# Cross-attention of a decoder layer: the two groups of transposes of the probabilities placed together behind the third query product

## What was changed

On TensorE, the first group of transposes moves from ahead of the third query product (`queries(it + 2, 2)`) to behind it, next to the second group. On VectorE, the rotation of that product moves ahead of the first group's low part. Nothing else differs, in the order of the other engines or in the waits.

```diff
@@ tensor, rest()
                     output(it, 0)
                     queries(it + 2, 1)
                     output(it, 1)
+                    queries(it + 2, 2)
                     turn(it + 1, 0)
-                    queries(it + 2, 2)
                     turn(it + 1, 1)
                     queries(it + 2, 3)
                     if it == 0:
@@ vector, rest()
                     invert(it + 1)
                     rotate(it + 2, 1)
                     add(it, 1)
+                    rotate(it + 2, 2)
                     turned_lo(it + 1, 0)
-                    rotate(it + 2, 2)
                     turned_lo(it + 1, 1)
                     rotate(it + 2, 3)
                     if it == 0:
```

## The program it belongs to

```python
q = (query @ Wq).reshape(nb, q_len, H, D).transpose(0, 2, 1, 3)
k = (key @ Wk).reshape(nb, q_len, KVH, D).transpose(0, 2, 1, 3)
v = (value @ Wv).reshape(nb, q_len, KVH, D).transpose(0, 2, 1, 3)
q = q * cos + _rotate_half(q) * sin
k = k * cos + _rotate_half(k) * sin
scores = jnp.einsum('bhqd,bhkd->bhqk', q, k) / jnp.sqrt(jnp.float32(D))
scores = jnp.where(mask == 0, jnp.float32(-1000000000.0), scores)
attn = jax.nn.softmax(scores, axis=-1)
x = jnp.einsum('bhqk,bhkd->bhqd', attn, v)
return x.transpose(0, 2, 1, 3).reshape(nb, q_len, H * D) @ Wo
```

## Baseline

| | |
|---|---|
| median of 3 runs | 1434.88 us (1432.6 to 1436.09) |
| the profiled execution's own time | 1437.98 us |
| its span | 1436.2 us |
| granted TensorE clock | 0.992 of full speed |
| TensorE matmul busy (PE) | 1398.4 us, 97% of the span |
| VectorE busy (DVE) | 1021.6 us, 71% |
| GpSimd busy (POOL) | 529.2 us, 37% |
| ScalarE busy (ACT) | 432.5 us, 30% |

### Its profile

How to read it: one execution, slowest core, us unless ns; L and a number is a source line. 1 busy time by engine, 2 the same in 40 slices (tenths; PEclk the granted TensorE clock), 3 DMA queues, 4 the chain that set the end, 5 groups by cost and what they waited for, 6 DMA issues and landing times.

```text
span 1436.2 us, 27963 instructions
## 1 busy us (share of the span) xinstructions
PE 1398.4 (97%) x11616; PEld 1157.3 (81%) x11616; DVE 1021.6 (71%) x1470; ACT 432.5 (30%) x733; POOL 529.2 (37%) x459
## 2 busy tenths in 40 slices
PE   7999999999997889999999999999999999999999
PEld 5788888788886678888888888888888888888787
DVE  3655552788889977777777777767767767778754
ACT  4211133555667333123123123122122122121421
POOL 4322220334443534344344344344344344342231
PEclk9999999999999989999999999999999999999999
DMA  8565330000005102011011011012011012003011
GB/s 248 158 213 167 125 96 8 2 17 25 10 3 148 30 16 75 30 45 46 30 45 51 25 45 59 16 45 60 15 46 59 16 45 60 16 16 115 1 59 59
DMA packets 79116, 84.09 MB, mean 59 GB/s; under 512 B 9824, under 2 KB 50928, under 8 KB 78736
## 3 DMA queue, kind: packets, MB, share of 16 engines
q1 hardware_dynamic: 68976, 63.42, 14.2%
q10 hardware_dynamic: 9216, 16.78, 3.7%
q0 software_dynamic: 800, 2.11, 0.5%
HBM read 59.22 MB, written 23.07 MB: 57 GB/s over the span
## 4 chain that ended last, share of the span: by engine, by line
PE 60%; POOL 3%; DVE 1%; issue 1%; ACT 0%; ACTq 0%
PE p_ps_y L1240 6%; PE p_ps_y L1242 6%; PE p_ps_y L1241 6%; PE p_ps_qk L75 4%; PE p_ps_qk L77 4%; PE p_ps_qk L76 4%; PE p_ps_s L1201 3%; POOL p_wo_lo L1164 3%; PE p_ps_s L1212 2%; PE p_ps_o L75 2%; PE p_ps_s L1242 2%; PE p_ps_s L1241 2%; PE p_ps_s L1240 2%; PE p_ps_o L76 2%; PE p_ps_o L77 2%; PE p_ps_s L1227 2%
## 5 line engine op out<-in xcount | busy, mean ns | idle before, releaser
L1619 POOL TENSOR_TENSOR p_q_rot<-p_q_rot,p_rb 128x512 f32<-128x512 f32 x128 | 167.6, 1309 | 324.7 <-DVE p_rb L171 324.7
L1240 PE MATMUL p_ps_y<-p_wo_hi,p_o_hi 128*128 128x512 f32 x384 | 151.2, 394 | 1.9 <-DVE p_o_lo L1494 1.3
L1241 PE MATMUL p_ps_y<-p_wo_lo,p_o_hi 128*128 128x512 f32 x384 | 149.5, 389 | 0.0
L1242 PE MATMUL p_ps_y<-p_wo_hi,p_o_lo 128*128 128x512 f32 x384 | 149.5, 389 | 0.0
L75 PE MATMUL p_ps_qk<-p_xt_hi,p_wq_hi 128*128 128x512 f32 x312 | 130.3, 418 | 1.0 <-issue 1.0
L999 POOL TENSOR_TENSOR p_pn<-p_p,p_inv 128x512 f32<-128x512 f32 x64 | 66.2, 1066 | 155.2 <-DVE p_inv L889 152.7
L77 PE MATMUL p_ps_qk<-p_xt_hi,p_wq_lo 128*128 128x512 f32 x312 | 122.9, 394 | 0.0
L76 PE MATMUL p_ps_qk<-p_xt_lo,p_wq_hi 128*128 128x512 f32 x312 | 121.9, 391 | 0.0
L1348 ACT ACTIVATE p_pt_hi<-p_ps_s 128x512 fp32r<-128x512 f32 x64 | 38.2, 599 | 255.2 <-PE p_ps_s L1212 255.2
L1503 DVE TENSOR_TENSOR x_sb<-p_ps_y,x_sb 128x512 f32<-128x512 f32 x96 | 66.3, 691 | 68.4 <-PE p_ps_y L1242 67.4
L1354 ACT ACTIVATE p_o_hi<-p_ps_s 128x512 fp32r<-128x512 f32 x64 | 34.8, 595 | 232.2 <-PE p_ps_s L1227 232.2
(11 more groups left out here) (265 smaller groups left out, 3802.2 us busy)
## 6 DMA issues: line engine op xcount, KB each, us to landing
v_scratch<-p_v_out SPq DMA_DIRECT2D x32, 256.0 KB
k_scratch<-p_k_out SPq DMA_DIRECT2D x32, 256.0 KB, 2.1
p_raw<-in_wq SPq DMA_DIRECT2D x32, 256.0 KB, 3.1
p_raw<-in_wo SPq DMA_DIRECT2D x32, 256.0 KB, 2.6
p_k_t<-k_scratch ACTq DMA_DIRECT2D x32, 256.0 KB, 2.6
p_v_in<-v_scratch ACTq DMA_DIRECT2D x32, 256.0 KB, 2.9
x_sb<-in_x SPq DMA_DIRECT2D x16, 256.0 KB, 3.0
out<-p_y SPq DMA_DIRECT2D x16, 256.0 KB, 2.0
```

The lines of the kernel that those rows point to most:

```text
L1240: nc.tensor.matmul(ps_y[t][:, :], oh, w_hi["o"][h][:, :], start=(h == 0), stop=False)
L1241: nc.tensor.matmul(ps_y[t][:, :], oh, w_lo["o"][h][:, :], start=False, stop=False)
L1242: mm = nc.tensor.matmul(ps_y[t][:, :], ol, w_hi["o"][h][:, :], start=False, stop=(h == H - 1))
L1619: nc.gpsimd.tensor_tensor(q_rot[:, h, :], q_rot[:, h, :], rb[:, :], ALU.add).then_inc(q_added, 1)
```

## Measured

New time over old: 0.9971, so close to no change.

| | before | after |
|---|---|---|
| median | 1435.69 us (20 runs) | 1431.72 us (20 runs) |
| range | 1432.34 to 1438.43 us | 1428.65 to 1435.0 us |
| the profiled execution's own time | 1437.98 us | 1432.01 us |
| its span | 1436.2 us | 1430.2 us |
| granted TensorE clock | 0.992 | 0.993 |

The ratio is 0.9971, with a 95% interval of 0.9962 to 0.9981: 4.0 us less by the medians. I had forecast 1.5 us less.

The account below looks back on a forecast made before the run. TensorE was taken to bound the kernel. Two groups with their products fall from 6.42 to 6.37 us, 0.05 us an iteration, 1.5 us over 30 iterations, giving 1433.4 us, range 1429.5 to 1436.5 us.

Parts of the forecast that it names:

- That TensorE sets the pace: Where the change acts, TensorE is busy in 97% of the span, so only the time for its own list counts.
- That the transposes save nothing by themselves and the slower pitch behind them does: On TensorE, eight transposes save almost nothing over two fours; one product returns from 0.231 us pitch to 0.227 us.
- The size of it: Two groups and two query products on TensorE go from 6.42 to 6.37 us, a gain of 0.05 us an iteration.
- That nothing off TensorE ends late: On VectorE, the second low part still ends near 801.4 us, and the mix needing it starts at 807.05 us.
- I had feared that the two low parts: Low parts delay the fourth rotation and GpSimd's sum; TensorE waits 0.2 us an iteration, 1441 us; slower by over 0.3%: 0.06.

## Afterwards

### Why the time fell by more than twice what was forecast

The gain comes from TensorE's order, by joining two groups of four transposes into one of eight. Behind a group of transposes the long matmuls run for a while at a slower pitch, which I call the tail. Before, there were two such tails an iteration, of nine and ten slow matmuls; after, there is one, of two. With TensorE's order changed alone, an iteration of the loop takes 26.61 us, as in the full change, against 26.73 us before. With VectorE's order changed alone it stays at 26.73 us and the time at a ratio of 1.0001.

**That TensorE sets the pace: right.** It was busy for 106.41 of 106.50 us in the loop before and after, and a pace 0.116 us shorter, times 30 iterations, is 3.5 us of the 4.0 us measured. The rest lies within the uncertainty, since the interval goes from 2.7 to 5.5 us.

**That the transposes save nothing by themselves and the slower pitch behind them does: right.** Behind a group of four, the following product's last eleven matmuls take 2.54 us where an unbroken run takes 11 × 0.2267 = 2.49 us. The transposes' own cost is the same in either form: a group of four and the next matmul take 0.67 us, a group of eight and the next 1.11 us.

**The size of it: wrong, and this is the step that failed.** I put eleven matmuls at the slower pitch, 2.54 us, behind the joined group too. They took 2.50 us: of the eleven only two are slow behind eight transposes (0.232 and 0.231 us), against nine or ten behind four. So the change did not take away one slow tail of two, as I had counted, but nearly both. Two groups with their products took 6.43 us before, and one group with both products takes 6.33 us after: 0.09 us saved, where I had 0.05. Another 0.02 us comes from places that I held to be untouched. The first query product, behind the scores, went from 2.869 to 2.857 us, and the second output product, now no longer followed by transposes, from 2.726 to 2.720 us. The time fell inside my range because the range was wide against the gain, and not because the size was right: I had 0.05 us an iteration, and it was 0.12.

**That nothing off TensorE ends late: right.** Both low parts of the transposed probabilities are done at 797.9 us, and the mix that needs them begins at 803.4 us. I had feared that the two low parts, now directly ahead of the fourth rotation on VectorE, would push it past the next scores and make the kernel slower. They did not: VectorE waited 0.19 us for TensorE before that rotation.

What the joining needs is that TensorE doesn't wait inside the joined group. With the eight transposes put ahead of the third query product instead of behind it, the second half of the probabilities was normalised only when the first four transposes were about done. The group took 0.83 us in place of 0.79, the product behind it 2.84 us in place of 2.82, an ordinary iteration took 26.58 us, and of the measured time nothing was gained (ratio 1.0003, 0.9992 to 1.0013). In the iterations of that kernel in which the halves were ready in time, the group and the product had the changed kernel's lengths.

The slower tail is not a fixed price for each interruption. With the transposes in four groups of two, with 6 matmuls between them, an iteration took as long as with two groups (26.62 us between groups, before 26.63). There the interruptions fell into tails that were still running, so this doesn't say what a group of two costs when a whole product follows. Nor does it hang on the product: with two groups moved behind the third and the fourth query product, an output product had the same 2.54 us. Nor on the copies of the transposes out of PSUM: held back until the product was done, they left it at 2.54 us.

What stays open is the mechanism of the tail, why it is shorter behind eight transposes than behind four, and why even the product behind the scores, far from the change, has a shorter tail in the kernels with groups of eight or of two than in all kernels with groups of four. The Trainium skill, page "TensorE: Matmul & The Clock Gate", section "Architectural detail: the array is 16× 32×32, not 1× 128×128", says that TensorE's queue is 64 deep and may take weight loads ahead of running matmuls; no run here shows whether the tail has to do with that. In the traces the next weight load starts within 0.01 us of each long matmul behind the first, inside the tail and behind it alike. The tail behind eight has the two pitches, 0.232 and 0.231 us, with which the longer tail behind four ends. The granted clock was 1.00 in both kernels from 540 to 1300 us, which is nearly all of the loop behind its first iteration, so the clock is not the cause. The page "Perfetto Trace Analysis" of the Trainium skill, section "Matmul Optimizations", wants matmuls back to back in batches because the engine's power follows its use; the batches did pay here, but at an unchanged clock.

Open too is a part of the measured time. TensorE's order alone gave a ratio of 0.9987 (0.9976 to 0.9998), the full change 0.9971 (0.9962 to 0.9981), though the loops are equal in the traces. The intervals overlap, and VectorE's order alone gave nothing. A part goes with the granted clock of the whole execution. It was 0.9927 on average with TensorE's order alone, against 0.9940 for the kernel before on that chip and 0.9938 for the full change. The kernel before is about 1 us slower for each 0.001 less (1433.1 us at 0.996, 1437.3 us at 0.992). By this estimate some 1.3 of the missing 2.2 us come from the clock, and TensorE's order alone would give about 3.1 us at an equal clock. I take the rest for chance. Not excluded are a contribution that VectorE's order makes only together with the other, and an effect of TensorE's order on the clock itself.

### What to carry to other kernels

Where TensorE is full, count the long matmuls behind short ones at their own pitch, and look how long the slower pitch lasts: here grouping eight short matmuls instead of four and four was worth 0.12 us in 26.7. Join such groups only at a place where everything that they read has been ready for some time, since a wait of 0.04 us inside the group, with the longer tail behind it, ate half of the gain. And test a price per interruption by adding interruptions: here two more cost nothing, and the simple explanation was gone. Put them where the cost of the last one has run out, or the test can't tell a missing price from a shared one.

### What the runs showed of the hardware

- Start to start, an unbroken run of 128x512 fp32r matmuls has 0.2267 us. The Trainium skill, page "TensorE: Matmul & The Clock Gate", section "Back-to-back issue gap", gives N / 2.4 + 2.5 ns as the isolated gap between matmuls, about 216 ns at 512 columns, and about 131 ns for a sustained stream in which each matmul has its own weight load. The traces here, with a weight load for each matmul, have 11 ns more than the first and agree with neither; the measured pitch decides.
- A 128x128 transpose of f32 costs 0.11 us in a row of them: four more in the group added 1.11 − 0.67 = 0.44 us.
- Behind the first long matmul after 4 transposes, nine or ten have a mean pitch of 0.231 to 0.232 us; after 8 transposes two have it, and then it is 0.227 us. After the last of four pairs of transposes it was four. So the tail doesn't simply grow or shrink with the group. The length of each product behind a group varied by no more than 0.02 us over the iterations looked at, in the kernels before and after.
- The executions of one kernel go over 6 us, and much of that goes with the granted clock of the whole run: in 35 executions the kernel before took 1433.1 us on average at 0.996 and 1437.3 us at 0.992. In the profile the clock is 1.00 in the steady loop, but a mean of 0.74, of time at the levels of 1.2 and 2.4 GHz, in the 20 us where the loop of the cross-attention begins; TensorE had gaps there and was busy for 13.92 of the 20 us, and for 4.59 of the 10 us from 494 us on, ahead of the fall. The rows are of the kernel before; the second gives TensorE alone. In the traces of the eight kernels this stretch had between 0.66 and 0.83. They also differ elsewhere (0.91 to 1.00 in the first 40 us). The spread hides changes of 0.1%.

```profile
500.00:520.00 20.00, 13.92 (x123) 11.81 (x122) 16.01 (x25) 9.96 (x15) 7.11 (x6) 0.74 0.00 1
```

```profile
494.00:504.00 10.00, 4.59 (x23) 1.00 0.18 52
```
